# A graph kernel on one Trainium2 core: 100 instead of 104 groups of edges in the first pass, edge groups beside all 25 tiles of the last pass, and the joining of four tables moved into the node stage

### What is the reference?

```python
# first layer: weighted sum over edges, a product with a 128x128 matrix, relu, residual
h = relu(layernorm(x));  x = x + gcn(h, edge_index, edge_weight, kernel, bias)
# second layer: every edge (src, dst) sends a message both ways
h = relu(layernorm(x))
msg_fwd  = concat([h[src], edge_attr]) @ W_fwd  + b_fwd
msg_back = concat([h[dst], edge_attr]) @ W_back + b_back
agg = segment_sum(concat([msg_fwd, msg_back]), concat([dst, src]), n)
cnt = segment_sum(1, concat([dst, src]), n)
agg = agg / (cnt + 1e-7)
y = where(agg >= 0, agg, 0.01 * agg) + h
out = x + gamma * (y - mean(y)) * rsqrt(var(y) + 1e-5) + beta
```

### What does the change do?

- `first_layer` takes three groups instead of four beside the slots 0, 1, 2 and 25: 100 groups in all. The dense work of a slot is spread evenly over its 24 or 32 steps.
- `dense_sums` takes 102 groups: four in the prologue, four beside each of the tiles 0 to 23, two beside tile 24. It no longer joins the tables; it ends when the last indirect DMAs and stores have landed.
- `last_nodes` loads the four tables in five pieces of ten tiles and adds them in SBUF, the first piece on VectorE (three additions), the others on GpSimd, ahead of each piece's transposes. h1 and x1 go from whole arrays to rings of three and four pieces.
- Its counts and biases are cut into three bf16 parts each, and the fifth product takes bf16 operands with 18 filled rows (three groups of six); 18 DMAs bring the counts' rows into place and six the biases', where there were two and two.
- The path for general inputs (`load_sums`), which does not run here, loses its joining.

```diff
@@ -71,11 +71,12 @@
 DST0 = S0 * 2 * P
 GPI = 4
 W = 64
-G1 = GPI * 2 * DS
+LIGHT = (0, 1, 2, 2 * DS - 1)
+G1 = GPI * 2 * DS - len(LIGHT)
 NB = NG - G1
 GL = 4
-PG = 6
-BT = (NB - PG) // GL
+PG = 4
+GL_LAST = NB - PG - GL * (SUPER - 1)
 PAIRS = P
 HH = 2 * HI
 ROUND = 12582912.0
...
@@ -824,13 +823,39 @@
 
             return isinstance(i, int) and 2 * i + kk == 2 * DS - 1
 
+        def groups_in(i, kk):
+
+            if not isinstance(i, int):
+                return GPI
+            k = 2 * i + kk
+            return 0 if k == 2 * DS else GPI - 1 if k in LIGHT else GPI
+
         def group(i, kk, gi):
 
-            return GPI * (2 * i + kk) + gi
+            fewer = sum(k < 2 * i + kk for k in LIGHT) if isinstance(i, int) else 3
+            return GPI * (2 * i + kk) - fewer + gi
+
+        def in_ring(i, kk, gi):
+
+            return (group(i, kk, gi) if isinstance(i, int) else gi - 3) % 4
 
         def loads(i, kk, gi):
 
-            return GPI * i + (GPI * kk + gi - gi % 2) // 2 + 1
+            if isinstance(i, int):
+                return group(i, kk, gi) // 2 + 1
+            return GPI * i + (GPI * kk - 3 + gi - in_ring(i, kk, gi) % 2) // 2 + 1
+
+        def steps(i, kk):
+
+            return J * (groups_in(i, kk) or GPI)
+
+        def turn_at(i, kk, c):
+
+            return [b for b in range(BLOCKS + 1) if b * steps(i, kk) // BATCHES == c]
+
+        def pairs_at(i, kk, c):
+
+            return [n for n in range(BATCHES) if (2 * n + 1) * steps(i, kk) // (2 * BATCHES) == c]
 
         def group_at(g):
             return slice(g * GE, (g + 1) * GE) if isinstance(g, int) else bass.ds(g * GE, GE)
...
@@ -979,26 +1004,28 @@
                 k, hh = 2 * i + kk, kk % 2
                 first = isinstance(i, int) and i == 0
                 more = not (isinstance(i, int) and i == DS)
-                for c in range(C):
+                for c in range(steps(i, kk)):
                     gi, j = divmod(c, J)
                     if j == 0 and not last:
-                        spot_sums(group(i, kk, gi), gi % 2)
+                        spot_sums(group(i, kk, gi), in_ring(i, kk, gi) % 2)
                     if j == 0 and not (first and gi == 0) and not (last and gi > 0):
                         add_window(group(i, kk, gi) - 1)
-                    if not last and not (ends_groups(i, kk) and gi == GPI - 1):
+                    if not last and not (ends_groups(i, kk) and gi == groups_in(i, kk) - 1):
                         prepare(i, kk, gi + 1, j, True)
-                    if not first and c % STRIDE == 0 and 1 <= c // STRIDE <= BLOCKS:
-                        add_up(k, c // STRIDE - 1)
+                    for b in turn_at(i, kk, c):
+                        if not first and b > 0:
+                            add_up(k, b - 1)
+                    full = groups_in(i, kk)
                     for go in range(1, GOES):
-                        if not last and c == 2 * STRIDE * (go - 1) + 2:
+                        if not last and c == full * (go - 1) + full - 2:
                             one_hots(k, hh, go)
-                        if not last and c == 2 * STRIDE * (go - 1) + 3:
+                        if not last and c == full * (go - 1) + full - 1:
                             weigh(k, hh, go)
-                    if more and c == C - 6:
+                    if more and c == 7 * full - 2:
                         spread_places(k + 1, i, 1 - hh)
-                    if more and c == C - 4:
+                    if more and c == 7 * full:
                         one_hots(k + 1, 1 - hh, 0)
-                    if more and c == C - 3:
+                    if more and c == 7 * full + 1:
                         weigh(k + 1, 1 - hh, 0)
 
             loop(dve, slot)
...
@@ -1653,18 +1685,16 @@
             whole = turns_of(0, BLOCKS) + turns_of(1, BLOCKS)
             return slot, i * whole.count(slot) + before.count(slot) + 1
 
-        def loop(eng, pair_of_tiles, between=None):
-
-            pair_of_tiles(0, 0, True, False)
-            pair_of_tiles(0, 1, True, False)
-            with eng.Fori(1, BT // 2) as i:
-                pair_of_tiles(i, 0, True, False)
-                pair_of_tiles(i, 1, True, False)
-            pair_of_tiles(BT // 2, 0, True, False)
-            if between:
-                between()
-            pair_of_tiles(BT // 2, 1, False, False)
-            pair_of_tiles(SUPER // 2, 0, False, True)
+        def loop(eng, tile):
+
+            tile(0, 0, False)
+            tile(0, 1, False)
+            with eng.Fori(1, SUPER // 2 - 1) as i:
+                tile(i, 0, False)
+                tile(i, 1, False)
+            tile(SUPER // 2 - 1, 0, False)
+            tile(SUPER // 2 - 1, 1, False)
+            tile(SUPER // 2, 0, True)
 
         def group_at(g):
             return slice(g * GE, (g + 1) * GE) if isinstance(g, int) else bass.ds(g * GE, GE)
...
@@ -1706,24 +1736,17 @@
                 sp.sem_inc(store_turns, 1)
                 sp.dma_start(d.row_t[:, bass.ds(t * 2 * P, 2 * P)], row_stage[:, h, :]).then_inc(row_stored[h], 16)
 
-            def load(i, h, beside, last):
+            def load(i, h, last):
                 t = 2 * i + h
-                if beside:
-                    load_group(i, h, 0)
+                load_group(i, h, 0)
                 if not (isinstance(i, int) and t == 0):
                     store(t - 1, 1 - h)
-                if beside:
-                    for gi in range(1, GL):
-                        load_group(i, h, gi)
+                for gi in range(1, groups_in(i, h)):
+                    load_group(i, h, gi)
                 if last:
                     store(t, h)
 
-            def load_table():
-                for k in range(K):
-                    sp.wait_ge(added[k], 16 * (J // K) * NB)
-                sp.dma_start(d.src_attr[:], d.table(0)).then_inc(first_in, 16)
-
-            loop(sp, load, load_table)
+            loop(sp, load)
             for h in range(2):
                 sp.wait_ge(row_stored[h], 16 * ((SUPER + 1 - h) // 2))
 
...
@@ -1745,19 +1768,14 @@
 
             for gi in range(-PG, 0):
                 scatter_group(0, 0, gi)
-            with pool.Fori(0, BT // 2) as i:
+            with pool.Fori(0, SUPER // 2) as i:
                 for h in range(2):
                     for gi in range(GL):
                         scatter_group(i, h, gi)
-            for gi in range(GL):
-                scatter_group(BT // 2, 0, gi)
-
-            pool.wait_ge(first_in, 16)
-            for k in range(1, K):
-                if k > 1:
-                    pool.wait_ge(merged, 16 * (k - 1))
-                nc.gpsimd.dma_start(d.src_attr[:], d.table(k), accum_op=ALU.add).then_inc(merged, 16)
-            pool.wait_ge(merged, 16 * (K - 1))
+            for gi in range(GL_LAST):
+                scatter_group(SUPER // 2, 0, gi)
+            for k in range(K):
+                pool.wait_ge(added[k], 16 * (J // K) * NB)
 
         @block.vector
         def _(dve):
...
@@ -2120,33 +2138,14 @@
 
     with ExitStack() as ctx:
         sem = semaphores(nc, ctx, "load_")
-        loaded, acc_in, part_used = sem("loaded"), sem("acc_in"), sem("part_used")
-        part_in = [sem(f"part_in{h}") for h in range(2)]
+        loaded = sem("loaded")
         block = ctx.enter_context(nc.Block())
 
         @block.sync
         def _(sp):
             sp.dma_start(d.src_sums[:], d.src_t).then_inc(loaded, 16)
-            for h in range(2):
-                sp.dma_start(d.src_attr_half(h), d.table_half(0, h)).then_inc(acc_in, 16)
-            for k in range(1, K):
-                for h in range(2):
-                    if k >= 2:
-                        sp.wait_ge(part_used, 2 * (k - 2) + h + 1)
-                    sp.dma_start(d.part_half(h), d.table_half(k, h)).then_inc(part_in[h], 16)
-            sp.wait_ge(part_used, 2 * (K - 1))
             sp.dma_start(d.attr_by_dst[:], d.attr_t).then_inc(loaded, 16)
             sp.wait_ge(loaded, 32)
-
-        @block.vector
-        def _(dve):
-            dve.wait_ge(acc_in, 32)
-            for k in range(1, K):
-                for h in range(2):
-                    dve.wait_ge(part_in[h], 16 * k)
-                    if k >= 2:
-                        dve.wait_ge(part_used, 2 * (k - 2) + h + 1)
-                    nc.vector.tensor_tensor(d.src_attr_half(h), d.src_attr_half(h), d.part_half(h), ALU.add).then_inc(part_used, 1)
 
 
 def last_nodes(nc, d):
@@ -2158,12 +2157,22 @@
         sem = semaphores(nc, ctx, "n2_")
         PT = 10
         PIECES = NT // PT
+        ADDS = K - 1
+        PB = 2 * ADDS
+        spare_words = d.places[:].rearrange("p m t q -> p (m t q)").bitcast(F32)[0:NP, 0:2 * PT * F]
+        own_parts = sb("part", [NP, PB - 2, PT, F])
+        part = [own_parts[:, b, :, :] for b in range(PB - 2)] + [spare_words[:, b * PT * F:(b + 1) * PT * F].rearrange("p (t f) -> p t f", f=F) for b in range(2)]
         row_sums = sb("row_sums", [F, ROWS])
```

(151 more changed lines are left out.)

29 lines of the change are left out of this document (10 added, 19 removed).

### What did one profiled run look like?

One profiled execution on the slowest core, in us unless ns is written; L12 is line 12 of the kernel. 1 busy time (PEld: TensorE's weight loads), 2 busy tenths in 40 slices (PEclk: granted clock), 3 DMA queues, 4 the chain that ended last, 5 costly groups with the idle time before them and its releaser, 6 DMA issues. The chain is left out here.

```text
span 4061.8 us, 95211 instructions
## 1 busy us (share of the span) xinstructions
PE 3260.1 (80%) x28078; PEld 2702.3 (67%) x28078; DVE 2860.3 (70%) x7842; ACT 1576.2 (39%) x4152; POOL 3035.7 (75%) x1814
## 2 busy tenths in 40 slices
PE   3455698888998889889964699888988889899836
PEld 2454587777777777777744577666766667667626
DVE  9899887777777778777846766666666666666515
ACT  1040455555555555555525233233332333333204
POOL 5778688888888888788850788888888888888610
PEclk9787899999999999999986599999999899999968
DMA  9980687877777778778779589888898989888992
GB/s 167 262 286 16 148 144 139 144 136 142 141 137 144 138 140 144 134 138 146 139 125 251 87 141 144 133 134 135 136 139 128 136 137 137 134 134 136 142 160 77
DMA packets 1032612, 582.11 MB, mean 143 GB/s; under 512 B 607653, under 2 KB 944074, under 8 KB 1032084
## 3 DMA queue, kind: packets, MB, share of 16 engines
q0 software_dynamic: 257584, 174.71, 38.0%
q1 hardware_dynamic: 450376, 320.42, 30.3%
q10 hardware_dynamic: 324124, 80.38, 13.1%
HBM read 282.86 MB, written 238.48 MB: 128 GB/s over the span
## 5 line engine op out<-in xcount | busy, mean ns | idle before, releaser
L1742 POOL DMA_INDIRECT gcn_sums<-shared x784 | 1344.8, 1715 | 381.5 <-issue 194.6
L879 POOL DMA_INDIRECT gcn_sums<-fl_sums,fl_to_i x832 | 1360.6, 1635 | 303.2 <-DMA gcn_sums<-fl_sums,fl_to_i 145.3
L1934 PE MATMUL bank<-ds_counts,ds_parts 128*128 128x256 bf16 x3675 | 620.3, 283 | 74.4 <-ACT ds_row_stage L2033 74.4
L1969 ACT CAST ds_counts<-bank 128x392 bf16<-128x392 f32 x800 | 387.6, 487 | 685.0 <-PE bank L1893 667.5
L1107 ACT COPY fl_sums<-bank 128x256 f32<-128x256 f32 x832 | 313.6, 377 | 603.8 <-PE bank L1034 376.9
L1934 PEld LDWEIGHTS bank<-ds_counts,ds_parts 128*128 128x128 bf16 x3675 | 362.4, 101 | 183.3 <-issue 84.8
L1956 PE MATMUL bank<-ds_turned,ds_now 128*128 128x512 bf16 (+1 forms) x1950 | 475.7, 382 | 7.9 <-DMA ds_turned<-ds_counts 7.4
L1913 PE MATMUL bank<-shared 128*128 128x128 f32 x1568 | 373.0, 322 | 25.2 <-DVE shared L1809 25.1
L917 DVE SCALAR_TENSOR_TENSOR fl_same<-fl_key_b,fl_pat,bank 128x128 f32<-128x128 bf16 x832 | 275.1, 343 | 155.1 <-PE bank L1034 138.6
L1033 PE MATMUL bank<-fl_pay,fl_same 128*128 128x128 f32 x1664 | 335.7, 284 | 50.5 <-issue 32.4
L1029 PEld LDWEIGHTS bank<-fl_sum_hot,fl_attrs 128*128 128x128 f32 x1664 | 253.0, 191 | 171.9 <-issue 108.7
(11 more groups left out here) (271 smaller groups left out, 6340.2 us busy)
## 6 DMA issues: line engine op xcount, KB each, us to landing
fl_attrs<-in_edge_attr SPq DMA_DIRECT2D x104, 512.0 KB, 4.7
shared<-in_edge_attr SPq DMA_DIRECT2D x194, 256.0 KB
fl_rel_b<-offset_rows SPq DMA_DIRECT2D x104, 256.0 KB
fl_key_b<-key_rows SPq DMA_DIRECT2D x104, 256.0 KB
gcn_sums<-zeros SPq DMA_DIRECT2D x40, 640.0 KB
shared<-key_rows SPq DMA_DIRECT2D x98, 256.0 KB
gcn_sums<-fl_sums,fl_to_i POOLq DMA_INDIRECT x832
near<-src_float SPq DMA_DIRECT2D x1, 12892.0 KB
```

The source lines that it names most:

```text
L879: nc.gpsimd.indirect_dma_start(out=d.tab_gcn[j % K], out_offset=bass.IndirectOffsetOnAxis(ap=to_i[:, (GPI * kk + gi) % 4, j:j + 1], axis=0 ...
L1742: nc.gpsimd.indirect_dma_start(out=d.tab_gcn[j % K].rearrange("n (two f) -> (n two) f", two=2), out_offset=bass.IndirectOffsetOnAxis(ap=to ...
L1934: ins = nc.tensor.matmul(row_bank[:, 0:2 * P], parts[:, tile, s, :], counts[:, h, tile, :, :].rearrange("p b q -> p (b q)"), start=(tile = ...
L1969: nc.scalar.copy(to, pair_bank[batch % B][:, 0:PB * HH].rearrange("p (c k) -> p k c", c=PB)).then_inc(pair_copied, 1)
```

### How long did it take before?

| | us |
|---|---|
| time, median of 3 runs | 4065.53 (4058.59 to 4067.19) |
| the profiled execution's own time | 4063.57 |
| its span | 4061.8 |

### What was expected?

TensorE and the scatters were taken to share the bound in the first pass, with TensorE nearly full beside dense tiles. First pass -47, dense_sums -9 and last_nodes +7 made -49 us: 4016 us, range 3984 to 4042.

### What happened to the run time?

Change in run time: -0.45%.

The median is 4043.16 us (4026.74 to 4061.52, 14 runs) where the kernel before, in the same sessions, took 4059.48 us (14 runs). The ratio is 0.9955 with a 95% interval of 0.9939 to 0.9971: faster by 0.45%, some 18 us by the ratio (16.3 us between the two medians), where 49 us were forecast. The profiled execution took 4037.44 us, its span is 4035.5 us, 26.3 us shorter than that of before.

What follows compares the result with a forecast made beforehand.

Steps and rivals of the forecast that it cites:

- The node stage: forecast +7 us: In last_nodes: about 10 MB more to load, a start 10 to 15 us later, some 5 us given back; in sum +7 us.
- the later start: At the head of last_nodes: 24 small DMAs plus the first tables move the last bias row's landing by 10 to 15 us.
- the cheaper fifth product: In last_nodes: the fifth product gets cheaper and gives back some 5 us.
- the feared case: Loads of 23 MB at about half the hoped rate, last_nodes 200 us, light slots saving little: about 4080 us; slower had chance 0.04.
- The first pass: forecast -47 us: In the first pass: groups taken out of slot 0 and three other slots save 47 us.
- the price of a group taken out: In the first pass: a group is worth about 14 us in slot 0 and 11 us in the other three slots.
- dense_sums: forecast -9 us: In dense_sums: products end at about 3916, landing and barrier at 3924, where the joining held the stage until 3933: -9 us.
- the price of a group beside a tile: In dense_sums: tiles with groups take about 65.5 us, bare ones about 30, so a group costs about 9 us.
- The shorter prologue: At the start of dense_sums: two prologue groups fewer give -24 us.
- 8 us had been allowed for this stretch: At the end of dense_sums, behind the last product: landing and barrier add 8 us, from 3916 to 3924.

### Why was the prediction wrong?

The direction was right: the kernel took 0.9955 of the time before, and faster had been given a chance of 0.91. But the forecast gain of 49 us was 18 us by the ratio (26 us between the two profiled executions), and 4043.2 us lies outside the range of 3984 to 4042 us. By the two traces the change gained 61.9 us ahead of `last_nodes` and gave 35.6 us back in it, 21.8 of them because the additions that moved to GpSimd hold up VectorE. The forecast had three terms, and all three were mis-sized. One of them erred in the favourable direction by 23 us; that the miss was no larger is luck.

**The node stage: forecast +7 us, measured +35.6. This is the main cause of the miss.** The forecast priced the joining in last_nodes by its bytes and by the later start (10 to 15 us), took off 5 us for the cheaper fifth product, and put the twelve additions of tables on GpSimd at nothing. That is the step that failed: nothing stood in the sum for what these additions do to VectorE. From the counts' transposes to the end the stage took 125.4 us before and 161.0 after, and runs that each changed one thing split that (one trace each; unchanged code of this stage took 125.4 and 123.6 us in two traces, so parts of 2 us are within the scatter):

- The additions on GpSimd cost 21.8 us of it. With each of the twelve cut to one column of 128 and all loads kept, the stage took 139.2 us. VectorE's step that bends a tile (both inputs in SBUF) took 0.28 us alone and 2.7 us when it fell on a GpSimd addition; 50 of them took 20.6 us before, 44.9 after, 20.2 with the narrow additions. No engine waited for the result of an addition in the kernel after. With the additions made by VectorE itself, 1.49 us each instead of 2.9 to 3.1, the stage was 11.4 us shorter than after the change (149.6), though VectorE had 18 us more to do.
- TensorE ran slower too. From VectorE's first step on a product to the end (the loop) its granted clock was 0.81 before, 0.75 after and 0.81 with the narrow additions, and for the same products it was busy 74.7 us after and 68.9 with the narrow additions. How much of the 21.8 us this makes was not taken apart.
- The loads of the tables cost 8.9 us more: with the loads of the second to fourth table gone too, the stage took 130.3 us.
- The 4.9 us that are then left between 130.3 and the 125.4 of before are the sum of a longer head (from the counts' transposes to VectorE's first step on a product: 25.7 us instead of 15.5) and a shorter loop behind it. With six DMAs of counts instead of eighteen, and the additions on GpSimd as in the kernel after, the head took 23.4 us instead of 28.7 and the stage 154.0 instead of 161.0, so these twelve DMAs are worth 7.0 us. The loop without the additions and those loads is 104.6 us, 5.3 less than the 109.9 of before, close to the 5 us that the forecast gave to a bf16 fifth product. TensorE was busy with that product for 21.7 us before and 12.8 after, but no run took it alone, so its share of the loop is only argued.

The forecast of the start itself held: 10 to 15 us later were expected, 13.2 were measured. Its reason held in part. The small DMAs are on the chain, but so is a VectorE cast of the counts that took 4.46 us, about 4 us more than one of the same size just before it, and the forecast had no such step. The loads were the smaller part, as assumed, though not free; the feared case, loads so slow that the stage takes 200 us, did not come: in the first 46.8 us of the loop the DMA engines moved 299 GB/s.

The trace of before had the warning in it. Its first two beta additions on GpSimd ran from 3951.89 and from 3957.94, and VectorE's bending steps of 3953.60 and 3958.99 took 1.33 and 2.16 us:

```profile
3951.89 2.89 POOL L2218 TENSOR_TENSOR n_x<-n_x,n_per_feature 128x1280 f32<-128x1280 f32 x1 [12.30 <-DMA n_per_feature<-in_L_gnn_beta]
3957.94 3.06 POOL L2218 TENSOR_TENSOR n_x<-n_x,n_per_feature 128x1280 f32<-128x1280 f32 x1 [3.15 <-DMA n_x<-x]
```

```profile
3953.60 1.33 DVE L2247 SCALAR_TENSOR_TENSOR n_leaky<-shared 128x128 f32<-128x128 f32 x1
...
3958.99 2.16 DVE L2247 SCALAR_TENSOR_TENSOR n_leaky<-shared 128x128 f32<-128x128 f32 x1
```

The Trainium skill, page "SBUF — State Buffer", section "Who interferes with whom", says that a VectorE instruction with two SBUF inputs contends with a GpSimd instruction that reads SBUF, and that the ports the two engines share are an exclusive lock. The traces agree: the step with one input from PSUM kept its 0.35 us throughout, the bending step stretched to 2.7 us and ended with the addition. Two SBUF inputs are not the whole condition here: a step on n_stat with one (128x10) took up to 2.8 us too, where it had taken 0.17. And which of the steps is hit varies: the one that follows the bending step and reads n_leaky and h from SBUF took 0.28 us in all its 50 instances in the kernel after, but 16.7 us in sum before and 19.5 with the narrow additions, where 50 undisturbed ones are 14.0.

**The first pass: forecast -47 us, measured -26.4 between the two profiled traces (21.5 in the pass, 4.9 just behind it).** The step that failed is the price of a group taken out, forecast at 14 us in slot 0 and 11 us in each of the others: it was too high in three of the four light slots, those that take three groups instead of four. From one tile load to the next the last light slot took 46.5 us instead of 62.2, a gain of 15.7, but slots 0, 1 and 2 gained 7.4 (from the first indirect DMA on), 7.3 and 5.1. At the start of the pass the groups of the kernel before came faster, the first ones 11.8 us apart and not 15.9, and the dense work of a light slot is pressed into 24 steps; that this makes a group taken out there a cheap one is argued from the spacing and was not tested. The 22 slots that kept four groups took 64.0 us each (mean of six traces with the new first pass, 63.8 to 64.3) where the unchanged code took 63.7 and 63.2 in two traces: some 12 us are given back in slots that the change left at four groups. What makes them longer, and whether it is more than scatter, is open; no run took the first pass apart. The old pass took 1657.9 and 1641.8 us in its two traces and the new one 1629.9 in the mean of six, so the gain itself is known only to some 10 us, but no pair of these traces gives more than 32.2.

**dense_sums: forecast -9 us, measured -32.1.** The step that failed is the price of a group beside a tile, forecast at 9 us. I took the end of the scatters (3826) for the end of the last tile with groups. TensorE was through with that tile's row sums at 3797.2; the scatters run some 27 us behind. The two tiles with no groups thus took 43.2 and 45.1 us, not 30 each, and with four and two groups beside them the same tiles take 59.6 and 42.3. Six groups there cost 13.6 us instead of the forecast 54 (four beside the last tile but one, two beside the last). Part of this is that the bare tiles were not alone: without the accumulating DMAs of the joining the last one took 35.1 us, and the last dense product started 10 us sooner. The shorter prologue gave 17.8 us where 24 were forecast. And taking the joining out of this stage gave 22.1 us between the last product and the next stage, where some 39 were forecast: 8 us had been allowed for this stretch, and it took 28.7. With the joining taken out of the kernel before it took 7.2, as the last indirect DMA was issued 50 us ahead of the last product (3822.4 against 3872.8); with groups beside all tiles the last indirect DMA is issued 18 us behind the last product (3863.8 against 3845.8).

In sum dense_sums gave more than forecast, the first pass less, and last_nodes gave back 35.6 us, 30.7 of them by the joining moved into it (21.8 by the additions, 8.9 by the loads): it was taken off one path and put on another, where GpSimd's additions stop VectorE.

### What carries over to other kernels?

An idle GpSimd is not free beside a busy VectorE: here an addition with SBUF inputs on it held up VectorE steps whose inputs lie in SBUF until it ended, and left alone the step that reads its tile from PSUM. Before moving an addition there, look in the trace for VectorE steps of one shape with two durations; if they are there, VectorE doing the addition itself may be quicker (here by 11 us). And the price of a group at the edge of a stage is read from the engine that paces the tiles, not from a queue that drains behind it.

### What was not expected of the hardware?

- While GpSimd cleared 6400 bf16 columns (a memset from 3874.99 that took 5.43 us and only writes), a VectorE cast (50x256, n_count_parts) from PSUM took 0.42 us, and the next cast of the same size, from SBUF, took 4.45 us and ended 0.1 us behind the memset. This cast lay on the chain that set the start of last_nodes. The same page of the Trainium skill, "SBUF — State Buffer", section "Who interferes with whom", says that VectorE in a mode that uses both of its port pairs contends with GpSimd, and that a cast can enter such a mode; this row agrees, but no run took the memset away.
- Unchanged code of the first pass took 1657.9 us in one trace and 1641.8 in another, and six traces of the new one 1625.7 to 1636.4. A difference of some 10 us in a stage of this length can't be read from one pair of traces.
- The dense tiles' transposes by DMA and the joining's DMAs shared the engines, by one pair of traces at a cost of 10 us over two tiles: TensorE waited 16.6 us for the transposes to land with the joining and is not seen waiting for them without it, with the DMA share between 3830 and 3900 us at 1.27 in the trace with it.
